# Row sums of selected features moved from GpSimd to TensorE, with thresholds, normalisation and weight transfers in another order

## The chip, the cores and the metric

The kernel runs on one core of a Trainium2 chip. The metric is device time of one execution in microseconds. Three executions of the kernel before took 785.95, 781.15 and 784.22 us, median 784.22. Everything said of its inside comes from one further execution, taken with the hardware profiler.

## The reference, cut to what matters

Inputs are x and a context, each 8 x 256 x 1024 (batch, channel, position) in float32. Four blocks follow each other, each added to x; the change concerns the first:

```python
x = x + xattn(layernorm(x), ctx)          # channel selection and gate
x = x + ffn_lora(layernorm(x))            # routed low rank, 8 heads
x = x + softmax(layernorm(x) @ ctx.T) @ ctx
x = x + moe_lora(layernorm(x))            # base weight and top-2 low rank

# inside xattn: C = 256 channels, k = 154
mask = one where the context is among the k largest of its position's channels
c_max, c_avg = max(mask * x), sum(mask * x) / k          # over channels
s_max, s_avg = max((1 - mask) * x), sum((1 - mask) * x) / (C - k)
A1 = sigmoid(relu(batchnorm(conv7([c_max, c_avg]))))     # over all batches
A2 = sigmoid(relu(batchnorm(conv7([s_max, s_avg]))))
return mask * x * A1 + (1 - mask) * x * A2
```

Batch normalisation takes its mean over all 8 batches, so no gate exists before all batches have their maxima and averages.

## The kernel before, in words

`build_kernel` has two phases with a barrier between them. `phase_channels` finds masks and gate coefficients for all batches; `phase_stream` then streams 16 tiles of 128 rows through all four blocks. Each engine has its own program, in the order written, and semaphores tie them.

`phase_channels` is a software pipeline over batches. Positions lie on the 128 partitions as 8 chunks (`DC`), channels along the free axis. For batch b:

- TensorE turns the context (`turn_keys`, L411, four groups of two chunks into `c_ps`), and ScalarE copies it to `keys` (L276). TensorE also sums each position's keys by products with a column of ones (`sum_keys`, L421).
- From these sums VectorE makes the first threshold (`first_aim`, L542). Four times ScalarE counts keys above the threshold (`count_pass`, L266, 8 instructions and 8 accumulator reads) and VectorE corrects it (`steer_by`, small 128x8 operations from L550 on; each signals the next through `chain`).
- `last_pass` (L582) counts at the final level, `put_away` (L589) writes `shut`, keys with those above pushed far down. In the next step `nearest` (L594) finds the eight largest of `shut`, `end_key` the one that is rank 154, TensorE's `prove` (L446) sums the rows that succeeded, and `settle` (L610) writes the mask.
- ScalarE sums and squares the rows of x (L286, L296), GpSimd makes the factor and normalises (`xn`, L364), TensorE turns `xn` into `x_ps` (`turn_x`, L432) and sums it by ones (`sum_x`, L440).
- `features` on VectorE makes mask times x with its maximum (L644, `cruc`), and x minus that with its maximum (L652). GpSimd's `gather` folds `cruc` from 256 to 16 columns in four additions (L369 to L375) into `part_sums`.

In step b VectorE has three batches in hand: b (first two corrections), b-1 (last two, `last_pass`, `put_away`) and b-2 (mask and features). Steps run from 0 to 9. ScalarE's step b counts (b, 0), (b-1, 2), (b, 1), (b-1, 3), then copies keys of b+1 and reads x of b. TensorE's step b: `prove(b-2)`, `sum_keys(b+1)`, `turn_keys(b+1)`, `turn_x(b-1)`, `sum_x(b-1)`. SP issues all loads but one in the order in which they stand, each behind the semaphore that frees its buffer.

In steps 0 and 1 six weight matrices (`items`) pass through: landed in halves of `cruc`, turned by TensorE into `x_ps`, their high parts made by ScalarE (`hi_parts`, L257), low parts by VectorE (`lo_parts`, L536). There are two slots, so a transfer waits for an earlier weight to be turned. At the start VectorE makes two convolution bands (L520, L522). At the end it reduces `part_sums` (L710), TensorE convolves (L482, into `z_ps`), and a chain of small operations ends in `dcoef` (L737).

## Time and profile before

| | us |
|---|---|
| median of three executions | 784.22 |
| profiled execution, whole | 784.37 |
| its span in the profile | 782.6 |
| first VectorE threshold of batch 0 (L542) | 17.87 |
| start of `nearest`, step 2 | 82.27 |
| start of `nearest`, step 7 | 221.90 |
| start of `nearest`, step 9 | 272.90 |
| first gate of `phase_stream` (L1120) | 296.1 |

The page counts 784.37 us for the execution and 782.6 for the span between first and last instruction. Its second section shows the span in 40 slices of 19.6 us; the first 15 are `phase_channels`. There VectorE is at 8 or 9 tenths from slice 5 to 14, ScalarE at 6 to 9 from slice 4 to 12, GpSimd at 4 or less, and TensorE at 2 to 7, from the second slice under a clock of five tenths. In `phase_stream` TensorE is at 9 tenths with its clock at 9. Busy time alone does not tell which engine sets a stage's pace; for that one reads the instructions in order of time, and what the idle time in front of them ended with.

### The profile page before, as it was taken

How to read it: one execution, taken by the hardware profiler on the slowest of the kernel's cores; microseconds unless marked ns; L12 is line 12 of the kernel's file. 1: busy time of each engine (PE TensorE's matmuls, PEld its weight loads, DVE VectorE, ACT ScalarE, POOL GpSimd, SP SyncE). 2: the span in 40 equal slices, each digit the busy share in tenths (PEclk: the TensorE clock that was granted, in tenths of full speed). 3: DMA queues.
4: the chain of work that ended last, by engine and by line, in shares of the span. 5: the costliest groups of instructions: out<-in, count | busy, mean ns of one | idle time of the engine just before them, and what ended most of it. 6: DMA issues, size and time to landing. Idle time of an engine off the chain costs nothing.

```text
span 782.6 us, 12343 instructions
## 1 busy us (share of the span) xinstructions
PE 609.3 (78%) x3922; PEld 452.2 (58%) x3922; DVE 584.0 (75%) x1624; ACT 359.5 (46%) x1001; POOL 183.1 (23%) x216
## 2 busy tenths in 40 slices
PE   6543777566725523666599999999999999999997
PEld 5543777565625523554466666666666666666643
DVE  5213898999889974776878888888888878867542
ACT  2558976977974225633423532533335323223100
POOL 1010314303413300031231242142412421424110
PEclk9555555555555555778799999999999999999999
DMA  5380022202100007313002021120220200200001
GB/s 217 57 241 1 28 81 108 85 26 108 54 2 0 1 1 268 108 53 110 0 30 80 28 81 54 54 93 15 81 80 28 79 28 29 82 0 29 28 28 54
DMA packets 30409, 49.49 MB, mean 63 GB/s; under 512 B 18688, under 2 KB 18688, under 8 KB 30352
## 3 DMA queue, kind: packets, MB, share of 16 engines
q1 hardware_dynamic: 30208, 48.32, 18.3%
q10 hardware_dynamic: 144, 0.52, 0.2%
q8 instruction: 22, 0.36, 0.2%
q14 instruction: 35, 0.29, 0.1%
HBM read 40.45 MB, written 8.39 MB: 62 GB/s over the span
## 4 chain that ended last, share of the span: by engine, by line
PE 48%; DVE 8%; issue 3%; ACT 2%; POOL 1%; DVEq 0%; POOLq 0%
PE bank L758 28%; PE q_small L758 5%; PE turned_ps L810 5%; PE f_small L758 2%; PE turned_ps L1016 2%; PE turned_ps L1010 2%; PE l_small L758 2%; DVE resid L1191 1%; DVE nq_st L788 1%; DVE resid L1277 1%; DVE nl_st L788 1%; ACT gate L1120 1%; DVE nq_lo L820 1%; DVE nf_lo L820 1%; ACT base_hi L1127 1%
## 5 line engine op out<-in xcount | busy, mean ns | idle before, releaser
L266 ACT ACTIVATE compared<-keys,lower 128x256 bf16<-128x256 f32 x256 | 126.0, 495 | 40.2 <-DVE lower L542 25.6
L758 PE MATMUL bank<-base_hi,nf_hi 128*128 128x512 f16 x256 | 97.1, 379 | 0.9 <-DVE resid L1191 0.9
L758 PE MATMUL bank<-base_lo,nf_hi 128*128 128x512 f16 x256 | 97.0, 379 | 0.0
L758 PE MATMUL bank<-base_hi,nf_lo 128*128 128x512 f16 x256 | 97.0, 379 | 0.0
L421 PE MATMUL aim_ps<-ones,c_in 128*128 128x1 f32 x256 | 53.0, 341 | 10.9 <-issue 10.3
L421 PEld LDWEIGHTS aim_ps<-ones,c_in 128*128 128x128 f32 x256 | 52.8, 318 | 11.6 <-issue 11.6
L1191 DVE SCALAR_TENSOR_TENSOR resid<-bank,resid 128x512 f32<-128x512 f32 (+1 forms) x64 | 42.4, 688 | 17.5 <-PE bank L758 17.5
L432 PE MATMUL x_ps<-ident,xn 128*128 128x128 f32 x128 | 28.3, 413 | 33.0 <-DVE maps L652 33.0
L1120 ACT ACTIVATE gate<-mask,coef,dcoef 128x128 f32<-128x128 uint8 (+1 forms) x128 | 50.8, 483 | 3.7 <-PE turned_ps L1016 2.9
L411 PE MATMUL c_ps<-ident,c_in 128*128 128x128 f32 x128 | 31.1, 426 | 23.5 <-ACT keys L276 23.5
L266 ACT ACTIVATION_READ_ACCUMULATOR compared<-keys,lower 128x1 f32 x256 | 48.1, 188 | 0.0
L816 ACT ACTIVATE nq_hi<-turned_ps 128x1024 f16<-128x1024 f32 x16 | 16.4, 1023 | 69.1 <-PE turned_ps L810 69.1
L432 PEld LDWEIGHTS x_ps<-ident,xn 128*128 128x128 f32 x128 | 25.8, 223 | 35.0 <-issue 27.3
L796 POOL TENSOR_SCALAR nf_ve<-nf_mv 128x1 f32<-128x1 f32 x16 | 3.5, 219 | 181.1 <-issue 118.1
L758 PE MATMUL bank<-ctx_parts,e_hi 128*128 128x512 f16 x128 | 41.0, 404 | 5.3 <-DVE e_lo L1262 5.3
L364 POOL TENSOR_SCALAR xn<-x_in,rstd_x,shift 128x1024 f32<-128x1024 f32 x16 | 19.0, 1195 | 106.1 <-DVE maps L644 106.0
L758 PE MATMUL q_small<-ctx_parts,nq_hi 128*128 128x256 f16 x256 | 42.8, 273 | 0.0
L758 PEld LDWEIGHTS bank<-base_hi,nf_lo 128*128 128x128 f16 x256 | 25.0, 98 | 30.2
L981 POOL TENSOR_TENSOR resid<-resid,bias_bc 128x1024 f32<-128x1024 f32 (+1 forms) x16 | 37.8, 2359 | 20.2 <-DVE nf_xn L803 20.2
L411 PEld LDWEIGHTS c_ps<-ident,c_in 128*128 128x128 f32 x128 | 26.5, 234 | 26.7 <-ACT keys L276 14.4
L440 PEld LDWEIGHTS sums_ps<-ones,xn 128*128 128x128 f32 x256 | 41.2, 255 | 0.0
L440 PE MATMUL sums_ps<-ones,xn 128*128 128x1 f32 x256 | 40.4, 292 | 0.0
(216 smaller groups left out, 1641.0 us busy)
## 6 DMA issues: line engine op xcount, KB each, us to landing
x_in<-in_x_dram SPq DMA_DIRECT2D x16, 512.0 KB, 4.2
resid<-in_x_dram SPq DMA_DIRECT2D x16, 512.0 KB, 4.1
q_c_in<-in_ctx_dram SPq DMA_DIRECT2D x16, 512.0 KB, 3.3
out_dram<-resid SPq DMA_DIRECT2D x16, 512.0 KB, 2.9
c_in<-in_ctx_dram SPq DMA_DIRECT2D x15, 512.0 KB, 6.5
b_in<-in_L_ffn_W_base_dram SPq DMA_DIRECT2D x8, 512.0 KB, 4.6
c_in<-in_ctx_dram ACTq DMA_DIRECT2D x1, 512.0 KB, 4.8
cruc<-in_L_ffn_A_dram SPq DMA_DIRECT2D x1, 512.0 KB
```

The source lines that it names most:

```text
L266: last = act.activation(compared[b % 2][:, u, :], keys[b % 3][:, u, :], ACT.Sign, bias=lower[b % 3][:, u:u + 1], accum_out=signs[b % 3][:, ...
L364: pool.tensor_scalar(xn[h][:, :], x_in[b % 2][h][:, :], rstd_x[:, n:n + 1], shift[:, h:h + 1], ALU.mult, ALU.add).then_inc(x_normed, 1)
L411: last = pe.transpose(c_ps[:, at:at + P], c_in[b % 2][h][:, c * P:(c + 1) * P], ident[:, :])
L421: last = pe.matmul(mom_ps[b % 2][:, c:c + 1], c_in[b % 2][h][:, c * P:(c + 1) * P], ones[:, 0:1], start=(h == 0), stop=(h == CH - 1))
L432: last = pe.transpose(x_ps[:, u, h * P:(h + 1) * P], xn[h][:, u * P:(u + 1) * P], ident[:, :])
L440: last = pe.matmul(sum_ps[:, DC * b + c:DC * b + c + 1], xn[h][:, c * P:(c + 1) * P], ones[:, 0:1], start=(h == 0), stop=(h == CH - 1))
L758: last = pe.matmul(acc, w, m, start=(first and n == 0), stop=(final and n == len(pairs) - 1))
L810: last = pe.transpose(self.turned_ps[:, c * P:(c + 1) * P], self.xn[:, c * P:(c + 1) * P], self.ident[:, :])
L816: act.activation(self.hi[s][:, :], self.turned_ps[:, :], ACT.Copy).then_inc(self.hi_ready, 1)
L981: pool.tensor_tensor(r, r, bias_bc[:, :], ALU.add).then_inc(f_biased, 1)
L1120: last = act.activation(gate[:, c, :], mask[:, batch, c, half * P:(half + 1) * P], ACT.Identity, bias=coef[:, 1, bass.ds(n, 1)], scale=dco ...
L1191: dve.scalar_tensor_tensor(r, acc[:, :], scale, r, ALU.mult, ALU.add).then_inc(added, 1)
```

## The change

`gather` and GpSimd's foldings go. TensorE's new `fold(b)` sums `cruc` by 16 products of the identity with 16 channels of all 8 chunks each, accumulated into `fold_ps` (8 chunks by 16, a part of `aim_ps`); VectorE reduces that straight into `maps` between `last_pass` and `put_away`. ScalarE's sums of the last batch go too.

VectorE makes the first threshold of batch b+1 ahead of `features`, no longer behind `last_pass`; that of batch 0 comes from its own reductions of `keys` instead of `sum_keys(0)`. The subcrucial half of `features` moves ahead of the steer (b, 1). The bands are made in step 0.

On TensorE `sum_x(b-1)` stands ahead of `fold(b-2)`, `turn_x(b-1)` and the second half of `turn_keys(b+1)`. GpSimd normalises batch b once `shut` of batch b-1 is written, formerly once the first crucial feature of that batch was.

Weights 0 to 3 have slots of their own (halves of `cruc`, and `xn`) and are loaded without a wait; VectorE makes both of their parts. The two up matrices are loaded behind x of batch 2, and split in the last steps.

TensorE's program from the start through step 0. Before:

```order
L468 MATMUL sums_ps<-scale_mv,ones 128x1
L421 MATMUL aim_ps<-ones,c_in 128x1 x16
L411 MATMUL c_ps<-ident,c_in 128x128 x16
L421 MATMUL aim_ps<-ones,c_in 128x1 x16
L411 MATMUL c_ps<-ident,c_in 128x128 x8
L400 MATMUL x_ps<-ident,cruc 128x128 x8
L400 MATMUL x_ps<-ident,cruc 128x8 x8
L400 MATMUL x_ps<-ident,cruc 128x128 x16
L411 MATMUL c_ps<-ident,c_in 128x128 x8
```

After:

```order
L465 MATMUL sums_ps<-scale_mv,ones 128x1
L389 MATMUL c_ps<-ident,c_in 128x128 x16
L401 MATMUL aim_ps<-ones,c_in 128x1 x16
L389 MATMUL c_ps<-ident,c_in 128x128 x8
L378 MATMUL x_ps<-ident,cruc 128x128 x8
L378 MATMUL x_ps<-ident,xn 128x8 x8
L378 MATMUL x_ps<-ident,cruc 128x128 x8
L389 MATMUL c_ps<-ident,c_in 128x128 x8
```

The 16 key sums (128x1) in front of the first turns are gone, and one weight of eight turns has left step 0.

TensorE's program of step 3, from the proof product on. Before:

```order
L446 MATMUL sums_ps<-n_good,ones 128x1
L421 MATMUL aim_ps<-ones,c_in 128x1 x16
L411 MATMUL c_ps<-ident,c_in 128x128 x16
L432 MATMUL x_ps<-ident,xn 128x128 x16
L440 MATMUL sums_ps<-ones,xn 128x1 x16
```

After:

```order
L438 MATMUL sums_ps<-n_good,ones 128x1
L401 MATMUL aim_ps<-ones,c_in 128x1 x16
L389 MATMUL c_ps<-ident,c_in 128x128 x8
L421 MATMUL sums_ps<-ones,xn 128x1 x16
L433 MATMUL aim_ps<-cruc,ident 128x128 x16
L412 MATMUL x_ps<-ident,xn 128x128 x16
L389 MATMUL c_ps<-ident,c_in 128x128 x8
```

The products with `cruc` are new, x sums stand in front of x turns, and half of the key turns stands last.

VectorE's program at the end of step 2. Before:

```order
L575 SCALAR_TENSOR_TENSOR level<-lower,go 128x8
L582 TENSOR_SCALAR above,count<-keys,level 128x256 x8
L542 TENSOR_SCALAR lower<-aim_ps,first_low 128x8
L588 TENSOR_SCALAR rank<-count 128x8
L589 SCALAR_TENSOR_TENSOR shut<-above,keys 128x2048
L594 MAX near<-shut 128x8 x8
```

After:

```order
L591 SCALAR_TENSOR_TENSOR level<-lower,go 128x8
L598 TENSOR_SCALAR above,count<-keys,level 128x256 x8
L723 TENSOR_REDUCE maps<-aim_ps 128x8
L604 TENSOR_SCALAR rank<-count 128x8
L605 SCALAR_TENSOR_TENSOR shut<-above,keys 128x2048
L611 MAX near<-shut 128x8 x8
```

The threshold (`lower`) has left this place, and the reduction of `aim_ps`, which holds the folded sums, stands there. The threshold's new place is ahead of the features:

```order
L584 TENSOR_TENSOR lower<-lower,go 128x8
L585 RECIPROCAL back<-off 128x8
L589 TENSOR_TENSOR gain<-gain,bend 128x8
L558 TENSOR_SCALAR lower<-aim_ps,first_low 128x8
L661 ISA cruc,maps<-mask,x_ps 128x256
```

It follows the second steer of the step directly.

The diff, cut to its core:

```diff
-        w_in = [cruc[:, 4 * s:4 * s + 4, :].rearrange("p u c -> p (u c)") for s in range(2)]
+        cruc_half = [cruc[:, 4 * s:4 * s + 4, :].rearrange("p u c -> p (u c)") for s in range(2)]
+        up_in = [sb(f"up_in{i}", [P, D], F32, scope) for i in range(2)]
+        w_in = [cruc_half[0], xn[0], cruc_half[1], xn[1], up_in[0], up_in[1]]
         above = sb("above", [P, DC, C], BF16, scope)
...
+        w_ps = [x_half[0], x_half[1], x_half[0], x_half[1], c_ps, x_half[1]]
 
         mom_ps = [aim_ps[:, DC * j:DC * (j + 1)] for j in range(2)]
+        fold_ps = aim_ps[:, 128:256].rearrange("p (u n) -> p u n", u=DC)
         any_ps = sums_ps[:, B * DC:B * DC + 1]
         scale_ps = sums_ps[:, B * DC + 1:B * DC + 2]
         sum_ps = sums_ps[:, 0:B * DC]
-        z_ps = c_ps[:, 0:2 * B * DC]
...
-        w_loaded, w_turned = sems("w_loaded"), sems("w_turned")
...
 
             sp.dma_start(c_in[0][1][:, :], ctx_in[0, P:2 * P, :]).then_inc(c_loaded[0][1], 16)
-            load_weights(0)
+            load_keys(1)
             sp.dma_start(taps[:, :], env["conv_w"].rearrange("a c t -> (a c t)").partition_broadcast(P)).then_inc(taps_in, 16)
-            load_weights(1)
-            load_keys(1)
+            for n in range(4):
+                load_weights(n)
             load_x(0)
             sp.dma_start(env["br_bc"][:, :], env["br0"].partition_broadcast(P)).then_inc(small_in, 16)
             sp.dma_start(env["bias_bc"][:, :], env["b_base"].partition_broadcast(P)).then_inc(small_in, 16)
             sp.dma_start(bn[:, 0:1], env["bn_gamma"].partition_broadcast(P)).then_inc(small_in, 16)
             sp.dma_start(bn[:, 1:2], env["bn_beta"].partition_broadcast(P)).then_inc(small_in, 16)
-            for n in range(2, N_ITEMS):
-                load_weights(n)
             load_x(1)
-            for b in range(2, B):
+            load_keys(2)
+            load_x(2)
+            for n in (4, 5):
+                for c in range(DC):
+                    sp.dma_start(w_in[n][:, c * P:(c + 1) * P].rearrange("p (h r) -> p h r", h=H),
+                                 items[n][0][:, c]).then_inc(w_loaded[n], 16)
+            for b in range(3, B):
                 load_keys(b)
                 load_x(b)
...
             copy_keys(0, range(4))
             for b in range(B + 1):
                 step(b)
-            act.wait_ge(counted[0], 4 * (B // 2))
-            for u in range(DC):
-                act.wait_ge(crucial_done, DC * (B - 1) + u + 1)
-                last = act.activation(compared[0][:, u, :], cruc[:, u, :], ACT.Copy,
-                                      accum_out=maps[:, 0, 1, B - 1, 1 + u:2 + u])
-            last.then_inc(last_summed, 1)
+            hi_of_up(4)
+            hi_of_up(5)
             act.activation(warm[:, :], ones[:, 0:1], ACT.Sigmoid)
             act.wait_ge(z_act_in, 1)
...
                     pool.wait_ge(x_turned, 4 * b)
                     pool.wait_ge(x_summed, b)
-                    pool.wait_ge(crucial_done, DC * (b - 1) + 1)
+                    pool.wait_ge(shut_ready, b)
+                else:
+                    pool.wait_ge(w_turned, 4)
                 for h in range(CH):
...
             def turn_weights(n):
-                _, rows, cols, _, _ = items[n]
-                s = n % 2
-                pe.wait_ge(w_loaded[s], arrived[n])
-                if n >= 2:
+                _, rows, cols, _, landed = items[n]
+                pe.wait_ge(w_loaded[n], landed)
+                if n in (2, 3):
...
@@ -416,6 +394,8 @@
                     pe.wait_ge(c_loaded[b % 2][h], 16 * (b // 2) + 16)
                 if b >= 1:
                     pe.wait_ge(aimed[(b - 1) % 2], 5 * ((b - 1) // 2) + 1)
+                if b >= 4:
+                    pe.wait_ge(folded, b - 3)
                 for c in range(DC):
                     for h in range(CH):
...
@@ -441,6 +422,17 @@
                                          start=(h == 0), stop=(h == CH - 1))
                 last.then_inc(x_summed, 1)
 
+            def fold(b):
+
+                pe.wait_ge(crucial_done, DC * b + DC)
+                if b + 3 < B:
+                    pe.wait_ge(aimed[(b + 3) % 2], 5 * ((b + 3) // 2) + 1)
+                if b >= 1:
+                    pe.wait_ge(folded, b)
+                for k in range(16):
+                    last = pe.matmul(fold_ps, ident[:, :], cruc[:, :, 16 * k:16 * k + 16], start=(k == 0), stop=(k == 15))
+                last.then_inc(folding, 1)
+
             def prove(b):
                 pe.wait_ge(proof, b + 1)
...
@@ -452,29 +444,36 @@
                     sum_keys(b + 1)
                     turn_keys(b + 1, (0, 1))
                 if b == 0:
-                    for n in range(0, 4):
+                    for n in range(0, 3):
                         turn_weights(n)
                 if b == 1:
-                    for n in range(4, N_ITEMS):
-                        turn_weights(n)
-                    pe.wait_ge(w_split, N_ITEMS)
+                    turn_weights(3)
+                    pe.wait_ge(w_split, 4)
+                if b == B:
+                    pe.wait_ge(keys_copied, 4 * B)
+                    turn_weights(4)
+                if real(b - 1):
+                    sum_x(b - 1)
+                if real(b - 2):
+                    fold(b - 2)
+                if real(b - 1):
+                    turn_x(b - 1)
                 if real(b + 1):
                     turn_keys(b + 1, (2, 3))
-                if real(b - 1):
-                    turn_x(b - 1)
-                    sum_x(b - 1)
 
             pe.wait_ge(scale_in, 1)
             pe.matmul(scale_ps[:, :], ones[:, :], scale_mv[:, 1:2], start=True, stop=True).then_inc(scale_all, 1)
-            sum_keys(0)
+            for h in range(CH):
+                pe.wait_ge(c_loaded[0][h], 16)
             turn_keys(0, range(4))
             for b in range(B + 2):
                 step(b)
 
             pe.wait_ge(crucial_done, DC * B)
             pe.wait_ge(split, 4 * B)
+            turn_weights(5)
             pe.wait_ge(maps_scaled, 2)
-            pe.wait_ge(chain, 2 * TAPS)
+            pe.wait_ge(banded, 2)
             n = 0
             for ch in range(2):
...
             dve.memset(maps[:, :, :, :, :].rearrange("p a b c d -> p (a b c d)"), 0.0).then_inc(maps_clear, 1)
+            for n in range(4):
+                dve.wait_ge(keys_copied, n + 1)
+                last = dve.tensor_reduce(row_sum[:, 2 * n:2 * n + 2], keys[0][:, 2 * n:2 * n + 2, :], AX_X, ALU.add)
+            link(last)
...
-            def lo_parts(n):
+            def split_weights(n):
                 _, _, cols, dest, _ = items[n]
...
+                dve.wait_ge(w_turned, n + 1)
+                src = [w_ps[n][:, half * HALF:(half + 1) * HALF].rearrange("p (c n) -> p c n", c=4)[:, :, 0:cols]
+                       for half in range(2)]
...
+                    last = dve.tensor_scalar(dest("hi", half), src[half], WS, None, ALU.mult)
+                link(last)
+                for half in range(2):
+                    last = dve.scalar_tensor_tensor(dest("lo", half), src[half], WS, dest("hi", half), ALU.mult, ALU.subtract)
                 last.then_inc(w_split, 1)
 
             def first_aim(b):
                 j = b % 3
-                dve.wait_ge(moments, b + 1)
+                if b == 0:
+                    dve.tensor_scalar(lower[0][:, :], row_sum[:, :], -1.0 / C, first_low[:, :], ALU.mult,
+                                      ALU.add).then_inc(aimed[0], 1)
+                    return
+                dve.wait_ge(moments, b)
                 dve.tensor_scalar(lower[j][:, :], mom_ps[b % 2], -KS / C, first_low[:, :], ALU.mult,
...
@@ -586,8 +602,9 @@
 
             def put_away(b):
                 hold(dve.tensor_scalar(rank[:, :], count[:, :], -1.0, float(TOP), ALU.mult, ALU.add))
-                link(dve.scalar_tensor_tensor(shut[:, :, :], above[:, :, :], -FAR_BELOW, keys[b % 3][:, :, :], ALU.mult,
-                                              ALU.add))
+                dve.scalar_tensor_tensor(shut[:, :, :], above[:, :, :], -FAR_BELOW, keys[b % 3][:, :, :], ALU.mult,
+                                         ALU.add).then_inc(shut_ready, 1)
+                dve.wait_ge(shut_ready, b + 1)
 
             def nearest():
...
                         last.then_inc(split, 1)
...
 
             first_aim(0)
 
             def step(b):
                 q, p = b - 2, b - 1
+
+                def weights(place):
+                    for n in SPLIT_IN.get((b, place), ()):
+                        split_weights(n)
+
                 if real(q):
                     nearest()
                     end_key(q)
                 if real(b):
                     steer_by(b, 0)
-                for n in AFTER_PASS.get((b, 0), ()):
-                    lo_parts(n)
+                weights(0)
                 if real(q):
                     settle(q)
-                for n in AFTER_PASS.get((b, 1), ()):
-                    lo_parts(n)
                 if real(p):
                     steer_by(p, 2)
-                work_left = None
+                weights(1)
+                if real(b + 1):
+                    first_aim(b + 1)
                 if real(q):
                     if q == 0:
                         dve.wait_ge(maps_clear, 1)
                     else:
-                        dve.wait_ge(folding, 3 * q - 2)
-                    work_left = features(q)
-                    for _ in range(8):
-                        next(work_left)
+                        dve.wait_ge(folding, q)
+                    features(q)
+                if b == 0:
+                    make_band(0)
                 if real(b):
                     steer_by(b, 1)
-                for n in AFTER_PASS.get((b, 2), ()) + AFTER_PASS.get((b, 3), ()):
-                    lo_parts(n)
-                for _ in work_left or ():
-                    pass
+                weights(2)
+                if b == 0:
+                    make_band(1)
                 if real(p):
                     steer_by(p, 3)
                     last_pass(p)
-                if real(b + 1):
-                    first_aim(b + 1)
+                if real(q):
+                    dve.wait_ge(folding, q + 1)
+                    dve.tensor_reduce(maps[:, 0, 1, q, 1:1 + DC], fold_ps, AX_X, ALU.add).then_inc(folded, 1)
...
@@ -706,10 +734,7 @@
                 ins.then_inc(tail, 1)
                 dve.wait_ge(tail, t["n"])
 
-            dve.wait_ge(folded, B - 1)
-            then(dve.tensor_reduce(maps[:, 0, 1, 0:B - 1, 1:1 + DC],
-                                   part_sums[:, :, :].rearrange("p (b c) n -> p b c n", b=B - 1), AX_X, ALU.add))
-            dve.wait_ge(last_summed, 1)
...
                 then(dve.tensor_scalar(zc[:, k, :], z[:, k, :], zm[:, k:k + 1], None, ALU.subtract))
             then(dve.tensor_tensor(zq[:, :, :], zc[:, :, :], zc[:, :, :], ALU.mult))
             dve.tensor_reduce(zs[:, :], zq[:, :, :], AX_X, ALU.add).then_inc(z_sums, 1)
```

## Rows read from the trace of the kernel before

**Rows 1.** The page, section 2: granted TensorE clock in 40 slices of 19.6 us.
```profile
PEclk9555555555555555778799999999999999999999
```

**Rows 2.** Busy by stretch: length, PE, PEld, DVE, ACT, POOL; PEclk, DMA share, GB/s.
```profile
0.00:17.87 17.87, 11.00 (x50) 10.26 (x50) 9.70 (x20) 3.25 (x5) 2.52 (x19) 1.00 0.65 237
17.87:82.27 64.40, 33.09 (x182) 30.80 (x182) 19.15 (x85) 42.60 (x140) 4.30 (x6) 0.55 0.39 91
...
166.44:193.48 27.04, 18.66 (x98) 17.80 (x98) 26.02 (x104) 22.30 (x78) 8.22 (x9) 0.56 0.21 79
...
221.90:250.27 28.37, 9.73 (x46) 9.68 (x46) 25.85 (x103) 22.33 (x81) 8.19 (x9) 0.50 0.00 1
...
272.90:296.12 23.22, 4.66 (x18) 4.14 (x18) 16.14 (x64) 5.09 (x19) 0.70 (x1) 0.50 0.00 1
296.12:782.60 486.48, 441.42 (x3072) 292.60 (x3072) 361.36 (x752) 169.31 (x353) 118.22 (x128) 0.95 0.17 61
```

**Rows 3.** VectorE in order of time, step 5: start us, duration us, what.
```profile
170.20 0.17 DVE L550 TENSOR_SCALAR off<-signs 128x8 f32<-128x8 f32 x1
...
173.43 0.17 DVE L550 TENSOR_SCALAR off<-signs 128x8 f32<-128x8 f32 x1
...
177.67 0.29 DVE L550 TENSOR_SCALAR off<-signs 128x8 f32<-128x8 f32 x1
178.00 2.27 DVE L551 TENSOR_TENSOR far<-off 128x8 f32<-128x8 f32 x1
...
183.28 0.42 DVE L652 CUSTOM_DVE_ANT_0 spare<-x_ps,cruc 128x256 bf16<-128x256 f32 x1
...
190.95 0.23 DVE L542 TENSOR_SCALAR lower<-aim_ps,first_low 128x8 f32<-128x8 f32 x1
```

**Rows 4.** GpSimd in order of time, the first folding of step 5.
```profile
177.90 2.34 POOL L369 TENSOR_TENSOR fold<-cruc 128x1024 f32<-128x1024 f32 x1
```

**Rows 5.** VectorE in order of time, the same steer undisturbed, in step 1.
```profile
70.90 0.17 DVE L550 TENSOR_SCALAR off<-signs 128x8 f32<-128x8 f32 x1 [1.14 <-ACT compared L266]
...
72.43 0.18 DVE L571 TENSOR_SCALAR gain<-bend,first_gain 128x8 f32<-128x8 f32 x1
```

**Rows 6.** TensorE in order of time, steps 5 and 7, and the band products.
```profile
170.30 6.97 PE L421 MATMUL aim_ps<-ones,c_in 128*128 128x1 f32 x32
...
184.20 3.65 PE L432 MATMUL x_ps<-ident,xn 128*128 128x128 f32 x16 [1.60 <-DVE maps L652]
187.64 4.03 PE L440 MATMUL sums_ps<-ones,xn 128*128 128x1 f32 x32
...
244.56 6.83 PE L440 MATMUL sums_ps<-ones,xn 128*128 128x1 f32 x32
...
286.82 2.90 PE L482 MATMUL c_ps<-maps,band 128*128 128x128 f32 x12 [9.93 <-DVE maps L718]
```

**Rows 7.** Timelines of PE, DVE, ACT and SP, start to step 1.
```profile
7.08 6.97 PE L421 MATMUL aim_ps<-ones,c_in 128*128 128x1 f32 x32
...
13.41 3.89 DVE L522 SCALAR_TENSOR_TENSOR band<-wide,taps,band 128x384 f32<-128x384 f32 x6
...
17.69 0.60 ACT L276 ACTIVATE keys<-c_ps 128x512 f32<-128x512 f32 x1 [0.26 <-PE c_ps L411]
...
26.05 5.32 SPq L214 DMA_DIRECT2D cruc<-in_L_ffn_B_dram  x8
...
52.02 6.96 PE L421 MATMUL aim_ps<-ones,c_in 128*128 128x1 f32 x32 [10.30 <-issue]
...
61.78 0.28 ACT L257 ACTIVATE down_hi<-x_ps 128x32 f16<-128x32 f32 x2 [12.13 <-PE x_ps L400]
```

**Rows 8.** Groups by line, VectorE: busy us, mean ns of one, idle before.
```profile
L1283 DVE SCALAR_TENSOR_TENSOR base_lo<-bank,base_hi 128x512 f16<-128x512 f32 x8 | 5.4, 681 | 5.3 <-ACT base_hi L1127 5.3
...
L710 DVE TENSOR_REDUCE maps<-part_sums 128x56 f32<-128x896 f32 x1 | 1.1, 1083 | 0.0
```

**Rows 9.** The page, section 5: the count's instruction on ScalarE.
```profile
L266 ACT ACTIVATE compared<-keys,lower 128x256 bf16<-128x256 f32 x256 | 126.0, 495 | 40.2 <-DVE lower L542 25.6
```

105 lines of the change are left out of this document (46 added, 59 removed).

## The prediction

> **What bounds the kernel now.** I read the busy shares over time, then the busy time by stretch, then single engines in order of time. The coarse picture first [rows 1]: TensorE's granted clock stands at half through most of the first 300 us and near full afterwards. By stretch [rows 2] the channel phase takes 296.1 us and the stream phase the other 486.5 us. The change touches only the channel phase, so I sum there alone. I cut it where VectorE begins `nearest` (L594) of batch step b, and call that moment T_b: T_2 = 82.27, T_7 = 221.90, T_8 = 250.27, T_9 = 272.90. Steps 2 to 6 together take 139.6 us, 27.9 each.
>
> In such a step VectorE is busy 26.0 of 27.0 us [rows 2], so it sets the pace. Its queue [rows 3], counted from T_5 = 166.44: the first steer begins at T + 3.8, the second behind the mask at T + 7.0, crucial features follow it, then at 177.67 a steer in which one 128x8 product takes 2.27 us; subcrucial features start at 183.28; last steer and last pass reach to 190.95, `shut` to 193.48. The product ends when GpSimd's first folding ends (177.90 + 2.34, [rows 4]). An undisturbed steer of the same length runs from 70.90 to 72.61 [rows 5]; this one from 177.67 to 183.28. So the foldings cost VectorE 5.6 - 1.7 = 3.9 us a step. The Trainium skill's page "SBUF — State Buffer" (section "SBUF: two separate sides") says that a VectorE operation with two SBUF inputs and a GpSimd operation lock each other out for a whole instruction; the trace agrees, 2.27 us against 0.17.
>
> TensorE in the same step [rows 6]: column sums of the keys from 170.30, 6.97 us for 32 half-products (two to a float32 product), then two groups of keys turned, then x turned in 3.65 us (16 turns) and x sums in 4.03. It is busy 18.7 of 27.0 us [rows 2].
>
> **The start and steps 0 and 1.** Before: key sums at 7.08, 6.97 us, ahead of the first turns; VectorE makes both bands until 17.4; first threshold at 17.87, first count at 18.3 [rows 7]. After: the turns follow where those sums stood, 6.8 us earlier, so the last key copy (17.69 + 0.60 before) ends near 11.5. VectorE reduces four 512-element rows; by the nearest row, a reduction of 896 in 1.08 us [rows 8], each is 0.6, so the last ends at 12.2 and the first count starts at 12.8. **Gain 5.5 us.**
>
> Steps 0 and 1 before hold waits that the weights cause [rows 7]: TensorE stands 10.30 us before the key sums at 52.02 since that batch is loaded behind the weight transfers, and ScalarE stands 12.13 us before a 0.28 us split behind those sums. Both go. I walked the new order with the durations above. Key sums of batch 1 run 13 to 18.5 (between the two clocks), half the next keys are turned by 20.5, the first weight (8 turns, half of the 3.65) by 22.3; VectorE splits each large weight in four operations of 0.68 [rows 8], 2.7 us, twice, until 29.7; the bands (six operations in 3.89, [rows 7], and one more: 4.35 each) follow there, beside ScalarE's key copies and x sums, which need the turns queued behind the weights (end 30) and stop at 32.5. ScalarE then runs four passes of 3.95 us (8 x 0.495, [rows 9]) to 49.3, VectorE the last steer, last pass, `shut`: **T_2 = 56.6** (54 to 60) against 82.27. Gain 25.7, the 5.5 included. Queued on SP now: x of batch 2 waits for the first normalising (about 42), the 16 up-weight transfers follow (8 of them are issued in 5.32 us, [rows 7], so 11 us), and keys of batch 3 only then, landing near 60. They are wanted at T_2 + 3.9 = 60.5: just hidden; up to 2 us if not.
>
> **Steps 2 to 6.** VectorE's own list now: 27.0 - 3.9 + 0.3 for reducing the 128 folded sums = 23.4. But two new waits tie it to TensorE. The threshold of the next batch moves from behind the last pass to T + 8.5, and needs key sums that end at T + 10.7 [rows 6]: 2.2 us of stall. And VectorE waits for `fold` ahead of `shut`. TensorE's order: proof product, key sums from T + 3.9 to 10.7, 8 turns 1.8, x sums 6.8 (half clock, the row at 244.56) to T + 19.3, and now the 16 identity products. Nearest row: twelve half-products of 128 columns take 2.90 us at half clock [rows 6], 0.242 each; 32 make 7.7 us. At full clock half, 3.9: those are both ends. Which clock? x sums behind the same 3.65 us of turns took 4.03 us at 187.64 and 6.83 at 244.56, and the granted clock of a whole step is 0.56 [rows 2]: the engine goes to 2.4 GHz behind some blocks of turns and not behind others, and key sums after a rest ran at 1.2. The fold is twice such a block, so I expect the rise inside it and take 6.4. Fold ends T + 25.7, the reduction and `shut` add 2.8: **28.4 us** a step. The rest of the turns come behind the fold, at the lifted clock 2.9 us, so ScalarE gets the last keys late and squares of x later still (of its 22.3 us a step [rows 2] 15.8 are counts; I give 3.2 of the other 6.5 to what follows the last copy): fold + 2.9 + 3.2, that is T' + 3.3, starts its next step. Two counts of 3.95 us from there let VectorE's second steer start at T' + 11.2, 4.2 later than at T + 7.0 [rows 3]; the last pass, T + 24.5 there and 20.6 without the stretch, with the threshold's 0.2 ends at T' + 25.0, just before the fold. A little full clock left over for the next key sums may shorten it; I take 28.1, between 26.5 (fold 2 us earlier, then the count chain holds) and 30 (all at half clock, ScalarE 6 us late). Five steps: 140.5 against 139.6, **a loss of 0.9**. The gain of 3.9 is spent on TensorE. The normalising on GpSimd moves to behind `shut`, and by ScalarE's lateness runs at T' + 4.5 to 6.9, when VectorE waits anyway: nothing.
>
> **Steps 7, 8 and the tail.** Step 7 has no key sums, but the late ScalarE holds it: 27.7 against 28.4, gain 0.7. Step 8: T + 6.6 x sums, 13.4 to 19.9 fold, 2.9 more: 22.8 against 22.6; its undisturbed steer does not help. Tail before: features end T_9 + 12, one reduction 1.08, maps ready at 13.9, band products 2.90 [rows 6, 8]. After: `fold` can start when the crucial features end, T_9 + 9.3, and takes 6.4; maps ready at 16.9; weight turn 5 fits beside; band products cost 1.5 to 2.9; lo_of_up(5) adds 0.6. ScalarE's eight sums go but were covered. 23.2 becomes 26.2 (25.5 to 28.7): **loss 3.0**.
>
> Sum: -25.7 + 0.9 - 0.7 + 0.2 + 3.0 = -22.3. The profiled execution took 784.4 us, practically the median 784.2: forecast **762 us**.
>
> **Rivals.**
> *A. The clock stays up.* TensorE now works most of each step and may hold 2.4 GHz. Then key sums end at T + 7.4, the fold at T + 15.7, and VectorE's own 23.4, with half a microsecond for hand-overs, is the step: 4.2 less in each of five, 741 us. Against it: at 2.4 GHz the work shrinks to some 15 us, rest comes back before the key sums, and behind such a rest they ran at half (170.30). Chance 0.10. The page "TensorE: Matmul & The Clock Gate" of the Trainium skill (section "What's actually happening") has the throttled clock as the default, released by activity and back after idleness. By that rule the busier list speaks for this case and the rest before the key sums against it; the trace shows both levels.
> *B. Half clock through the fold.* Steps of 30, tail 2.5 worse: 762 + 9.5 + 2.5 = 774. For it: the row at 244.56. Chance 0.12.
> *C. The early waits only shrink by half*, since all first transfers still share the queues (237 GB/s in the first 18 us [rows 2]). It saves 13 less: 775. Chance 0.08.
> *D. The other side: a half-product of the fold costs twice the band's*, as its moving side is picked in runs of 16. Fold 15.4: each of five steps then is 19.3 + 15.4 + 2.8 = 37.5, 47 us more in all; steps 7 and 8 and the tail lose 8 to 9 each: 762 + 47 + 25 = 834. The gain is gone from a fold of about 9.5 us: 3 more, in five steps, steps 7 and 8 and the tail, make 24. Against it: the band's moving side is runs of 8 at 0.242. Chance 0.03.
> *E. The fold does what I say, but VectorE's 2.27 us products are its own.* Then nothing in the steps changes, since TensorE holds them: 762 as well.
>
> **Numbers.** Forecast (E in it) 0.67. Its bounds: T_2 by 3 us either way, a step by 1.6 or 1.9 in each of five, tail by 0.7 and 2.5; not all at one end, so 752 to 772. The range goes to 750 and 775 and so takes in B and most of C; A and D, 0.13, stay outside. A measurement here tells about 1% (7.8 us) from no change. Faster needs under 776.4: 0.93; same 0.04; slower 0.03 (D).
>
> **What would show it.** First count near 12.8; T_2 near 57; no VectorE product over 0.4 us in steers; VectorE waits near 2 us at the moved threshold and up to 2 at the fold's reduction; fold blocks of 5.5 to 7.5 us, granted clock 0.6 to 0.75 in steps; steps near 28 us; 26 us from T_9. Wrong if steps come under 26 (clock or queue misread) or T_2 is past 62 (keys of batch 3, weights).

## The result, and the profile after

The changed kernel takes 795.55 us (median of four executions, 791.66 to 796.83) against 784.45 (781.15 to 785.95) for the kernel before in the same session: a ratio of 1.0139, 95% interval 1.0090 to 1.0188. It is slower by 1.4%, where 762 was forecast, and lies above the stated range of 750 to 775. The profiled execution took 796.35 us, with a span of 794.6.

T_b is again the start of `nearest` in step b. The span grew by 12.0 us, and the table says where:

| us | before | forecast | after | after - before |
|---|---|---|---|---|
| T_2 | 82.3 | 56.6 | 58.4 | -23.9 |
| steps 2 to 6 | 139.6 | 140.5 | 177.0 | +37.4 |
| step 7 | 28.4 | 27.7 | 28.3 | -0.1 |
| step 8 | 22.6 | 22.8 | 21.7 | -0.9 |
| T_9 to the first gate | 23.2 | 26.2 | 24.5 | +1.3 |
| stream phase | 486.5 | 486.5 | 484.7 | -1.7 |

So one line holds the miss, steps 2 to 6: five steps of 35.4 us on average where 28.1 were forecast. Step 7 is as forecast, though it has the same block of identity products. That is the first hint.

By stretch (length; busy time and count of PE, PEld, DVE, ACT, POOL; PE clock, DMA share, GB/s), the counterpart of [rows 2]:

```profile
0.00:58.41 58.41, 37.12 (x194) 35.15 (x194) 33.51 (x113) 41.39 (x130) 7.18 (x25) 0.78 0.59 162
...
166.16:200.63 34.47, 24.53 (x130) 24.24 (x130) 22.34 (x104) 22.31 (x78) 3.48 (x5) 0.60 0.17 62
235.44:263.69 28.25, 14.76 (x82) 14.46 (x82) 22.12 (x104) 27.45 (x96) 4.55 (x8) 0.64 0.01 2
309.86:794.60 484.74, 441.04 (x3072) 291.51 (x3072) 362.05 (x752) 169.08 (x353) 118.24 (x128) 0.95 0.17 61
```

In the second row, step 5, VectorE is busy 22.3 us of 34.5, TensorE 24.5, ScalarE 22.3. No engine is full any more: in the same step of the kernel before, VectorE was busy 26.0 of 27.0. GpSimd's 8.2 us shrank to 3.5, and VectorE's list shrank with it, as forecast. The step is now made of waits. The list of waits between 58 and 235 us (who waits, for what, us in total, times, longest) names them:

```profile
ACT keys L272 <- PE c_ps L389: 50.6, 4, 13.6
PEld aim_ps L433 <- issue: 32.7, 5, 6.9
DVE maps L723 <- PE aim_ps L433: 31.4, 5, 6.6
PE aim_ps L433 <- issue: 25.6, 4, 6.7
```

VectorE waits 6.3 us a step for the identity products (L433). TensorE stands some 6.5 us a step ahead of the same products, in four of the five steps "for issue", which is to say, for nothing that the profile can name. TensorE in order of time, step 5, the counterpart of [rows 6]:

```profile
170.02 6.96 PE L401 MATMUL aim_ps<-ones,c_in 128*128 128x1 f32 x32
176.84 1.95 PE L389 MATMUL c_ps<-ident,c_in 128*128 128x128 f32 x8
178.58 6.83 PE L421 MATMUL sums_ps<-ones,xn 128*128 128x1 f32 x32
191.93 6.07 PE L433 MATMUL aim_ps<-cruc,ident 128*128 128x128 f32 x32 [6.52 <-issue]
197.84 1.91 PE L412 MATMUL x_ps<-ident,xn 128*128 128x128 f32 x16
199.58 1.04 PE L389 MATMUL c_ps<-ident,c_in 128*128 128x128 f32 x8
```

VectorE in the same step, its last pass, the reduction and the next `nearest`, and one steer that waits:

```profile
173.42 0.17 DVE L566 TENSOR_SCALAR off<-signs 128x8 f32<-128x8 f32 x1 [3.54 <-ACT compared L262]
...
178.87 0.22 DVE L558 TENSOR_SCALAR lower<-aim_ps,first_low 128x8 f32<-128x8 f32 x1
...
191.68 0.08 DVE L598 DVE_READ_ACCUMULATOR above<-keys,level 128x1 f32 x1
198.04 0.29 DVE L723 TENSOR_REDUCE maps<-aim_ps 128x8 f32<-128x128 f32 x1 [6.27 <-PE aim_ps L433]
...
200.63 2.71 DVE L611 MAX8 near<-shut 128x8 f32<-128x256 f32 x8
```

The x sums end at 185.41, T_5 + 19.3, to the tenth as forecast, and the first threshold of the next batch (L558), begun at 178.87, has long been there. Yet the fold starts at 191.93, just as the last pass ends (191.68 + 0.08). Its 6.07 us, then the reduction with `shut`, follow one by one: the last pass ends at T + 25.6, the fold adds 6.2 and the rest 2.7, together 34.5 us.

Why does it wait for the last pass? `fold(b)` waits for `aimed[(b + 3) % 2] >= 5 * ((b + 3) // 2) + 1`. This semaphore gets five counts a batch, and the fifth is a bare increment that `last_pass` issues (L601), which is not an instruction with a bar in the profile; hence "issue". In one of the five steps, step 2, the trace does name it, on VectorE's sequencer:

```profile
85.60 6.32 PE L433 MATMUL aim_ps<-cruc,ident 128*128 128x128 f32 x32 [6.80 <-DVEq L601]
```

How it came to that: batches b+1 and b+3 share the semaphore. Before the change, `first_aim(b + 3)` stood behind `last_pass(b + 1)`, so that its count was the first of the next five. The change moved the guess ahead of steer and last pass; now it raises the count to five times a whole number, and the last pass makes it the "+ 1". The threshold is the same number, but the event that reaches it is another. Folds 0 to 4 have this wait (b + 3 < 8) and run in steps 2 to 6; fold 5 in step 7 has none:

```profile
247.54 6.96 PE L421 MATMUL sums_ps<-ones,xn 128*128 128x1 f32 x32 [8.12 <-DVEq L654]
254.36 5.60 PE L433 MATMUL aim_ps<-cruc,ident 128*128 128x128 f32 x32
```

There the fold follows the x sums without a gap.

### The profile page after: what moved, and what is told of

Its sections match the earlier page's. It is cut to its first block, busy times and chain, and to the rows that moved or that the text cites. A ratio compares the mean times of both kernels' runs of the same rounds, so it can differ in the third digit from the quotient of the medians.

```text
span 794.6 us, 12777 instructions
## 1 busy us (share of the span) xinstructions
PE 643.8 (81%) x4146; PEld 488.3 (61%) x4146; DVE 567.3 (71%) x1643; ACT 353.9 (45%) x977; POOL 150.2 (19%) x188
## 4 chain that ended last, share of the span: by engine, by line
PE 47%; DVE 8%; issue 3%; ACT 3%; POOL 1%; DVEq 0%; POOLq 0%
PE bank L785 27%; PE q_small L785 5%; PE turned_ps L837 5%; PE f_small L785 2%; PE turned_ps L1037 2%; PE turned_ps L1043 2%; PE l_small L785 2%; DVE resid L1218 1%; DVE nq_st L815 1%; DVE resid L1304 1%; DVE nl_st L815 1%; ACT gate L1147 1%; DVE nq_lo L847 1%; DVE nf_lo L847 1%; ACT base_hi L1154 1%
## 5 line engine op out<-in xcount | busy, mean ns | idle before, releaser
L262 ACT ACTIVATE compared<-keys,lower 128x256 bf16<-128x256 f32 x256 | 125.9, 493 | 19.3 <-DVE lower L584 14.1
L433 PE MATMUL aim_ps<-cruc,ident 128*128 128x128 f32 x256 | 48.5, 376 | 37.8 <-issue 25.6
L433 PEld LDWEIGHTS aim_ps<-cruc,ident 128*128 128x128 f32 x256 | 47.3, 289 | 38.1 <-issue 32.7
L421 PE MATMUL sums_ps<-ones,xn 128*128 128x1 f32 x256 | 55.4, 351 | 16.7 <-DVEq L654 11.3
L421 PEld LDWEIGHTS sums_ps<-ones,xn 128*128 128x128 f32 x256 | 55.3, 332 | 18.2 <-issue 12.7
L272 ACT ACTIVATE keys<-c_ps 128x512 f32<-128x512 f32 x32 | 17.5, 587 | 73.5 <-PE c_ps L389 73.4
L401 PE MATMUL aim_ps<-ones,c_in 128*128 128x1 f32 x224 | 46.6, 343 | 3.2 <-DVE lower L554 2.0
L401 PEld LDWEIGHTS aim_ps<-ones,c_in 128*128 128x128 f32 x224 | 46.4, 320 | 4.0 <-issue 4.0
L338 POOL TENSOR_SCALAR ve<-x_sq 128x2 f32<-128x2 f32 x8 | 1.9, 244 | 220.0 <-ACT x_seen L292 220.0
L785 PEld LDWEIGHTS bank<-base_hi,nf_hi 128*128 128x128 f16 x256 | 25.0, 98 | 26.5 <-DVE resid L1218 1.6
L785 PEld LDWEIGHTS bank<-base_lo,nf_hi 128*128 128x128 f16 x256 | 25.0, 98 | 25.2
```

The costliest lines, as they stand in the source:

```text
L262: last = act.activation(compared[b % 2][:, u, :], keys[b % 3][:, u, :], ACT.Sign, bias=lower[b % 3][:, u:u + 1], accum_out=signs[b % 3][:, ...
L272: act.activation(keys[b % 3][:, 2 * n:2 * n + 2, :], c_ps[:, (n % 2) * HALF:(n % 2 + 1) * HALF].rearrange("p (u c) -> p u c", u=2), ACT.Co ...
L401: last = pe.matmul(mom_ps[b % 2][:, c:c + 1], c_in[b % 2][h][:, c * P:(c + 1) * P], ones[:, 0:1], start=(h == 0), stop=(h == CH - 1))
L421: last = pe.matmul(sum_ps[:, DC * b + c:DC * b + c + 1], xn[h][:, c * P:(c + 1) * P], ones[:, 0:1], start=(h == 0), stop=(h == CH - 1))
L433: last = pe.matmul(fold_ps, ident[:, :], cruc[:, :, 16 * k:16 * k + 16], start=(k == 0), stop=(k == 15))
L785: last = pe.matmul(acc, w, m, start=(first and n == 0), stop=(final and n == len(pairs) - 1))
```

## The experiments

In the diffs a "-" line is the changed kernel's unless something else is said. The table gives the same cuts for all, in us. Each ratio below is to the kernel before as it ran beside that experiment, with a median of 784.70 us for e1 to e4 and 784.08 for e5 to e8.

| | median | T_2 | steps 2-6 | step 7 | step 8 | tail |
|---|---|---|---|---|---|---|
| before | 784.45 | 82.3 | 139.6 | 28.4 | 22.6 | 23.2 |
| after | 795.55 | 58.4 | 177.0 | 28.3 | 21.7 | 24.5 |
| e1_four | 761.88 | 58.9 | 143.5 | 26.5 | 21.8 | 24.5 |
| e2_four_late | 760.65 | 57.5 | 143.6 | 26.5 | 20.6 | 25.2 |
| e3_threshold_back | 806.04 | 66.1 | 179.0 | 28.3 | 21.7 | 24.5 |
| e4_before_nofold | 758.92 | 81.6 | 120.0 | 24.4 | 20.8 | 22.8 |
| e5_fold_free | 762.79 | 58.9 | 143.9 | 26.6 | 21.6 | 24.5 |
| e6_turns_first | 750.03 | 57.8 | 134.2 | 25.0 | 20.6 | 25.1 |
| e7_sums_in_copies | 748.76 | 58.5 | 132.2 | 24.9 | 20.6 | 25.0 |
| e8_one_product | 754.07 | 58.9 | 138.7 | 25.0 | 20.9 | 23.5 |

### e1_four: no fifth count

```diff
-                act.wait_ge(aimed[b % 2], 5 * (b // 2) + i + 1)
+                act.wait_ge(aimed[b % 2], 4 * (b // 2) + i + 1)
...
-                    pe.wait_ge(aimed[(b - 1) % 2], 5 * ((b - 1) // 2) + 1)
+                    pe.wait_ge(aimed[(b - 1) % 2], 4 * ((b - 1) // 2) + 1)
...
-                    pe.wait_ge(aimed[(b + 3) % 2], 5 * ((b + 3) // 2) + 1)
+                    pe.wait_ge(aimed[(b + 3) % 2], 4 * ((b + 3) // 2) + 1)
...
-                dve.sem_inc(aimed[b % 2], 1)
```

> Edit: the changed kernel with the fifth count per batch taken off the semaphore `aimed` (last_pass no longer raises it), and the three waits on it count in fours. Theory 1 (counted wait): in the changed kernel TensorE's fold(b) waits for a count of `aimed` that batch b+1's last pass raises last, so the fold can only start when VectorE's last pass of the step is over. Without the fifth count it waits for the threshold alone. Expect the fold to start behind the x sums, some 19 to 20 us into the step instead of 25 to 26, steps 2 to 6 of 27 to 29 us instead of 35.4 on average, and the whole near 760 us (755 to 768). Theory 2 (TensorE itself: its longer list at half clock sets the step, the idle time before the fold is only an effect of it): taking a count away changes nothing, 790 to 797 us.

Measured: 761.88 us (760.80 to 762.18), 0.9715 of before (0.9683 to 0.9747). Every operation that computes is as in the changed kernel, and 34 us are gone. TensorE in its step 6, which starts at 174.15:

```profile
186.56 6.83 PE L421 MATMUL sums_ps<-ones,xn 128*128 128x1 f32 x32
193.25 5.15 PE L433 MATMUL aim_ps<-cruc,ident 128*128 128x128 f32 x32
```

Fold at T + 19.1, behind the x sums. The three readers of the count were changed together here, so which of them cost the time is e5's question.

### e5_fold_free: only the fold's wait

```diff
-                if b + 3 < B:
-                    pe.wait_ge(aimed[(b + 3) % 2], 5 * ((b + 3) // 2) + 1)
```

> The changed kernel with five counts a batch kept as they are, also for ScalarE's first pass and for the key sums, and only TensorE's wait on the count ahead of the 16 identity products taken away (the products still wait for the crucial values of their batch, which VectorE writes behind that same first guess). Theory 1 (the count behind the identity products is the whole loss; the other two readers of the count come late enough): 762 us, as with four counts, steps 3 to 6 at 28 us. Theory 2 (ScalarE's first pass, which waits for the same count, carries a part): the count stands at the end of the last pass, T + 25.6 us in the changed kernel and earlier here, ahead of ScalarE's own start at T' + 3, so this gives at most 2 us a step: 762 to 775 us. Theory 3 (the loss is in another place, and the four counts helped by something else): 780 to 796 us.

Measured: 762.79 us (761.91 to 764.97), 0.9744 (0.9705 to 0.9783). These two lines alone give what e1 gave, within 0.9 us. ScalarE's first count, which reads the same semaphore, costs nothing measurable. With e1 the cause is shown from both sides: the count was made right in one, not waited for in the other, and each cut of the two rows in the table agrees within 0.4 us.

### e3_threshold_back: five counts, the guess back behind the last pass

```diff
-                if real(b + 1):
-                    first_aim(b + 1)
                 if real(q):
                     if q == 0:
...
                     last_pass(p)
+                if real(b + 1):
+                    first_aim(b + 1)
```

> Edit: the changed kernel with its five counts, and only the threshold of the next batch put back behind last_pass. Theory 1: nothing is lost, since the count that fold and ScalarE's first pass wait for is complete only after last_pass anyway; steps stay at 34 to 36 us, 793 to 798 us. Theory 3 (the early threshold is worth something to ScalarE, whose first count no longer waits): 3 us a step slower, 810 us or more.

Measured: 806.04 us, one execution, between the two forecasts. The steady steps are nearly what they were (179.0 for 177.0): with the guess behind the last pass, the count again comes behind the last pass, now by its place and not by its number. The size was missed, at the start: T_2 moved by 7.7 us and step 2 by 2.4. ScalarE in step 1 shows it, its first pass of batch 1 standing for the guess, which is now behind all of step 0's work on VectorE:

```profile
41.11 0.51 ACT L262 ACTIVATE compared<-keys,lower 128x256 bf16<-128x256 f32 x1 [8.53 <-DVE lower L558]
```

So the moved guess is worth some 8 us once, in step 0. What it is worth in a steady step this run can't tell, since the last pass holds these in both kernels.

### e4_before_nofold: the kernel before, GpSimd's four foldings shrunk

The "-" lines are of the kernel before; the other three foldings go the same way. The averages of the selected x are left out.

```diff
-                pool.tensor_tensor(fold[:, :, :], cruc[:, :, 0:C // 2], cruc[:, :, C // 2:C], ALU.add).then_inc(folding, 1)
+                pool.tensor_tensor(fold[:, 0, 0:1], cruc[:, 0, 0:1], cruc[:, 0, 1:2], ALU.add).then_inc(folding, 1)
```

> Edit: the kernel before, with GpSimd's four foldings shrunk to one element each (they keep their semaphores), so the crucial averages are left out of the result. It prices the foldings alone. Theory 1: the steer of 5.6 us falls to 1.7, steps 2 to 7 fall from 27.9 to about 24 us, step 8 by 1.8: 758 to 763 us. Theory 4 (the slow steers are VectorE's own or hide other waits): within 5 us of the kernel before, 780 to 785.

Measured: 758.92 us (757.45 to 761.54), 0.9691 (0.9653 to 0.9728). Steps 2 to 6 fall from 139.6 to 120.0, 3.9 us a step, which is just the price that the prediction read from one stretched steer ([rows 3], [rows 5]). VectorE's products in these lines, of this kernel between 81 and 247 us:

```profile
L554 DVE TENSOR_TENSOR far<-off 128x8 f32<-128x8 f32 x26 | 4.4, 168 | 0.9
```

and of the kernel before, between 82 and 273 us:

```profile
L551 DVE TENSOR_TENSOR far<-off 128x8 f32<-128x8 f32 x26 | 17.0, 654 | 0.9
```

A mean of 654 ns falls to 168. With the foldings gone and nothing put on TensorE, steps are 24.0 us, against 28.7 in e1, which has the rest of the change too. Where those 4.7 us lie is the question of the next runs.

### e2_four_late: reduce the folded sums a step later

On top of e1, so that `shut` need not wait for the fold; the "-" lines are of e1:

```diff
                     nearest()
                     end_key(q)
+                    if q >= 1:
+                        reduce_fold(q - 1)
...
-                if real(q):
-                    dve.wait_ge(folding, q + 1)
-                    dve.tensor_reduce(maps[:, 0, 1, q, 1:1 + DC], fold_ps, AX_X, ALU.add).then_inc(folded, 1)
...
+            reduce_fold(B - 1)
```

> Edit: as the first kernel, and VectorE's reduction of the folded sums moved from ahead of `shut` to the next step, behind end_key (the last one to the tail), so that VectorE no longer waits for the fold of the same step. Theory 1: with the fold off VectorE's path the step is bound by the ring proof product, key sums, turns, x sums, fold, turns on TensorE (about 25.7 us of work plus hand-overs) or by the counts: 25.5 to 27.5 us a step, so 8 us less than the first kernel, 748 to 757 us. Theory 2: again no change against the changed kernel, since TensorE's list is as long as before.

Measured: 760.65 us (760.46 to 762.15), 0.9708 (0.9676 to 0.9740), the same as e1: missed. With the fold's count put right, VectorE was hardly waiting for the fold any more (1.6 us in all between 58 and 250 us in e1, in two steps). What it waits for can be read in this kernel's step 6, which starts at 172.17, TensorE first, then ScalarE and VectorE:

```profile
191.95 5.34 PE L433 MATMUL aim_ps<-cruc,ident 128*128 128x128 f32 x32
197.12 1.91 PE L412 MATMUL x_ps<-ident,xn 128*128 128x128 f32 x16
198.87 1.04 PE L389 MATMUL c_ps<-ident,c_in 128*128 128x128 f32 x8
...
199.51 1.08 ACT L272 ACTIVATE keys<-c_ps 128x512 f32<-128x512 f32 x2 [5.44 <-PE c_ps L389]
...
179.26 0.17 DVE L566 TENSOR_SCALAR off<-signs 128x8 f32<-128x8 f32 x1 [3.04 <-ACT compared L262]
```

ScalarE stands 5.4 us for the last turns of the keys, which TensorE has queued behind the fold. Its copies, its squares of x and thus its first count of the next step come late, and VectorE waits for that count. The row at 179.26 is such a wait, 3.0 us at the start of step 6, behind the late copies of step 5.

### e6_turns_first: the turns of the keys ahead of the fold

On top of e2:

```diff
                     sum_x(b - 1)
+                if real(b + 1):
+                    turn_keys(b + 1, (2, 3))
                 if real(b - 2):
                     fold(b - 2)
                 if real(b - 1):
                     turn_x(b - 1)
-                if real(b + 1):
-                    turn_keys(b + 1, (2, 3))
```

> Four counts and the reduction of the identity sums in the next step (as in e2_four_late, 760.65 us, where that alone gave nothing), and on TensorE the second half of the next keys' transposes ahead of the identity products instead of behind them. Theory A (the ring that is left runs TensorE key sums, x sums, identity products, key transposes, then ScalarE's late copies, then its first count, which VectorE waits 2.8 to 3 us for in each step): the transposes end some 3 us earlier (they now wait for ScalarE's copies of the first half at about T + 20), ScalarE's copies with them, and each of six steps loses 1.5 to 3 us: 743 to 753 us. Theory B (the wait of VectorE for the first count comes from ScalarE's own work, not from TensorE): 758 to 762 us, no change against e2_four_late.

Measured: 750.03 us (749.33 to 752.05), 0.9578 (0.9539 to 0.9617). Theory A holds. Its step 5, from 165.00:

```profile
184.52 1.95 PE L389 MATMUL c_ps<-ident,c_in 128*128 128x128 f32 x8
186.26 4.55 PE L433 MATMUL aim_ps<-cruc,ident 128*128 128x128 f32 x32
190.64 1.91 PE L412 MATMUL x_ps<-ident,xn 128*128 128x128 f32 x16
...
185.65 0.60 ACT L272 ACTIVATE keys<-c_ps 128x512 f32<-128x512 f32 x1 [0.96 <-PE c_ps L389]
```

ScalarE's wait is 1.0 us in place of 5.4 (from T_2 to T_8 together 8.6 us in place of 29.5), and steps 2 to 6 take 26.8 us each. What the fold reaches into now is only the start of the next step, where TensorE stands for the proof anyway.

### e7_sums_in_copies: no key sums on TensorE

On top of e6: for batches 2 to 7 TensorE does not sum the keys, and the guess stands at the end of the step. The fold's wait on `aimed` is taken out too, as in e5.

```diff
+                    for u in range(2):
+                        last = act.activation(keys[b % 3][:, 2 * n + u, :],
+                                              c_ps[:, (n % 2) * HALF + u * C:(n % 2) * HALF + u * C + C],
+                                              ACT.Copy, scale=KS, accum_out=key_sum[:, 2 * n + u:2 * n + u + 1])
+                    last.then_inc(keys_copied, 1)
...
                     put_away(p)
+                if b >= 1 and real(b + 1):
+                    first_aim(b + 1)
```

> As e6_turns_first, and for batches 2 to 7 no key sums on TensorE: ScalarE's copies of the keys go chunk by chunk and leave the row sums (8 of 0.49 us, the pace of its counting passes, in place of 4 of 1.05), and the first guess of the next batch stands at the end of a step on VectorE, behind the shut keys. That takes 7 us of one-column products a step off TensorE. Theory A (TensorE's chain of 24 us a step is the bound in all the kernels with identity products): steps of 24 to 25.5 us, which is where the kernel before without foldings stood (24.3), so 733 to 743 us. Theory B (ScalarE is next at once: four passes 15.8, copies 4, x rows 5 us, plus its waits): steps of 26 to 27 us, 745 to 752 us.

Measured: 748.76 us (746.26 to 750.49), 0.9545 (0.9506 to 0.9585). Theory A falls: 7 us a step less for TensorE gave 0.4 a step, and the executions of e6 and e7 overlap (749.33 to 752.05 against 746.26 to 750.49), so that e7 is not shown to be faster. TensorE now waits, ahead of the turns too, where it waited for nothing in e6:

```profile
174.66 6.96 PE L429 MATMUL sums_ps<-ones,xn 128*128 128x1 f32 x32 [3.08 <-DVEq L667]
182.40 1.97 PE L397 MATMUL c_ps<-ident,c_in 128*128 128x128 f32 x8 [0.79 <-ACT keys L279]
```

The time is in range of theory B, but which of ScalarE's pieces holds the 26.4 us step was not taken apart.

### e8_one_product: the fold priced on TensorE

On top of e1, one identity product of 16; sums of 16 channels in place of 256.

```diff
-                for k in range(16):
+                for k in range(1):
```

> Four counts (as e1_four, 761.88 us), and of the 16 identity products of a batch only one is left (the sums of the crucial x are then of 16 columns instead of 256; that part of the output is left out). It prices the identity products on TensorE where nothing waits for the fifth count. Theory A (TensorE's chain bounds the steps at 28 us): 4.8 us less of TensorE ahead of the key transposes shortens each of seven steps by 2 to 3.5 us: 738 to 749 us. Theory B (the 28 us come from VectorE's and ScalarE's exchange of counts): the products lie beside other work and their loss changes nothing: 758 to 763 us.

Measured: 754.07 us (753.35 to 755.26), 0.9624 (0.9587 to 0.9661), between the theories: neither had the size. The steps are shorter than in e1 by 1.0 us in each of steps 2 to 6, 1.5 in step 7 and 0.9 in step 8, and the tail by 1.0. But the edit took less off TensorE than the 4.8 us that it was meant to. Step 5:

```profile
162.58 0.77 PE L433 MATMUL aim_ps<-cruc,ident 128*128 128x128 f32 x2
163.14 3.62 PE L412 MATMUL x_ps<-ident,xn 128*128 128x128 f32 x16
166.56 1.91 PE L389 MATMUL c_ps<-ident,c_in 128*128 128x128 f32 x8
```

In e1 the same three blocks took 5.48, 1.91 and 1.04 us. There the granted clock rose inside the fold, and the turns behind it ran at the full one; here the whole stretch was granted 0.50. From the fold's start to the end of the last turn it is 5.9 us in place of 8.1, and in steps 2 to 6 on average 2.8 us less. So this run prices 2.8 us of TensorE a step, not the products' own length. In e1's order the turns of the keys still end the step, as the row of ScalarE there shows:

```profile
193.53 1.08 ACT L272 ACTIVATE keys<-c_ps 128x512 f32<-128x512 f32 x2 [3.10 <-PE c_ps L389]
```

Shrinking the fold almost to nothing is thus worth less (7.8 us in all, 4.8 in steps 2 to 6) than moving it whole behind the turns (e6 against e2: 10.6 us, 9.4 in steps 2 to 6).

## Why the prediction was wrong

Point by point, in its own order.

**The start**: right. First count forecast at 12.8, and in the trace:

```profile
12.80 0.51 ACT L262 ACTIVATE compared<-keys,lower 128x256 bf16<-128x256 f32 x1 [1.33 <-DVE lower L554]
```

T_2 came at 58.4 for 56.6, inside the bounds of 54 to 60. The loads of the up weights took longer to issue than forecast (7.33 and 5.73 us for 8 each, against 5.32 in [rows 7]), so that the keys of batch 3 are issued at 55.11. Still nothing waits for them, as forecast: in step 2 the key sums follow the proof product without a gap. Rival C is out with it.

**Steps 2 to 6**: wrong, by 36.5 us in all. The step that failed is "TensorE's order: proof product, key sums from T + 3.9 to 10.7", which goes on to the x sums' end at T + 19.3 "and now the 16 identity products", together with "two new waits tie it to TensorE". It let the fold start when the x sums end. The wait on `aimed` ahead of the products stands in the diff, and the prediction gives it no time, as one may for a wait on the next threshold, which is there long before. It was a third new tie, and the other way round: TensorE to VectorE's last pass. With it the fold starts at T + 25.8 and not T + 19.3, and each of five steps has some 6.5 us that nothing covers. The other items of the list were close: key sums end T + 10.8 (10.7), x sums T + 19.3 (19.3), fold block 5.5 to 6.4 us (6.4), ScalarE's next step at T' + 3.1 (3.3). Of the two ties that it did name, the first cost nothing where 2.2 us were forecast: the second steer starts at T + 11.2, as the same paragraph of the prediction works out, so that the threshold comes at T + 12.7 and finds its key sums done. No steer was stretched: all 32 of VectorE's products `far` (L567) took 166 to 169 ns. With e4, where the same happens once the foldings are gone, that clears E.

**Step 7**: 28.3 for 27.7, close, and the one place in the changed kernel where the fold follows the x sums as forecast. But in e1 and e5, without the wait in the steps before, it takes 26.5 and 26.6, so that the agreement is in part luck. **Step 8 and tail**: 21.7 for 22.8, 24.5 for 26.2, each forecast some 1 to 2 us too high.

**The rivals**: the time landed on the side of D, slower than before, by another mechanism. D's price was wrong: a half-product of the fold took 6.07 / 32 = 0.19 us over the block and some 0.22 in the part at half clock, less than the band's 0.242, not twice that. Its frame, though, was the right one: a fold that ends late is paid in each of the five steps. Nothing of the sort was written down for a fold that *starts* late. A also fell: the clock in step 5 was 0.60. B fell: the granted clock in the folds of steps 2 to 6 was 0.58 to 0.68, and only the fold of step 8 (6.61 us at 0.56) came near to half clock throughout.

When the wait is taken away (e1, e5) the kernel takes 761.9 and 762.8 us, where 762 was forecast. The agreement is partly luck: in e1 T_2 is 2.3 us above its term and steps 2 to 6 are 3.0 above, against 1.2, 1.0 and 1.7 below in step 7, step 8 and the tail, and 1.7 below in the stream phase, which I had taken as unchanged. The gain at the start was real in every version that kept the moved guess, 23 to 25 us. The forecast's second idea for the steps, that the 3.9 us which GpSimd gives back are spent on TensorE, held in size (28.7 us a step in e1, 24.0 in e4), but I had charged it to the fold's end, forecast at T + 25.7 just behind the last pass at T + 25.0. In e1's step 5 the fold (5.48 us, where 6.4 were forecast) ends at T + 24.6 and the last pass at T + 25.4: the two changed places, and the chain of counts sets that step. Shortening TensorE's list by 2.8 us a step (e8) gives 1.0. More hangs on the order: the turns of the keys ended at T + 16 before, and at T + 27 with x sums, fold and turns of x ahead of them; e6 moves them ahead of the last two and wins 1.9 us a step.

**Best version**: e6 at 750.03 (or e7 at 748.76) beats both kernels; e6 is 4.2% below before. What stays open is the rest to the 24.0 us steps of e4, some 2.8 us a step: no run takes it apart.

## What to carry to other kernels

A wait on a counting semaphore is for the n-th increment, whoever makes it. When a change moves a producer past another producer of the same semaphore, list the increments in their new order and ask for each waiter which one reaches its number; a number that was not changed may now stand for the last event of the step. In this profile such a wait showed in four of five steps as "issue" ahead of an instruction whose named inputs were long done, with its start on the end of something unrelated. Look at the order too: here a late block stood ahead of a short one that another engine needed (the fold ahead of the key turns), and moving it was worth 1.9 us a step, where shrinking it to a sixteenth was worth 1.0.
